# An audio tower on eight cores: the last steps of the later units' norms move from VectorE to GpSimd

## What was changed

For norms "a" (before the first attention) of pairs 2 and 3, "c", "d" and "f" of units 2 to 4, and "r" of pairs 0 to 2, VectorE still makes sum, centring and Newton round, and GpSimd makes the rest: the product with the root, for "d" also the product with gamma and the sum that makes h2. That is 20 operations on 94 x 256 elements (2 + 3 + 9 + 3 + 3) that were VectorE's. GpSimd's steps are plain products and sums of two tensors, so the constant factor that VectorE's three-operand form applied goes into the bias of ScalarE's exponential, and the sign into the centring. Each such norm has a centred tile and a small tile of its own. The ring of gate rows that come by DMA has 8 places instead of 12. The orders of all four engines and the counts of FILLS are laid anew.

```diff
-GATES = 12
+GATES = 8
...
+NORMED = {"a": ["hn0"], "c": ["hn1"], "d": ["dg", "dn", "h2"], "f": ["hn2"], "r": ["hn3"]}
+NORMED_BY_POOL = {"a": (2, PAIRS), "c": (2, PAIRS + 1), "d": (2, PAIRS + 1), "f": (2, PAIRS + 1), "r": (0, PAIRS - 1)}
+NORMED_BY_VECTOR = {"a": 0, "c": 0, "d": 0, "f": 0, "r": PAIRS - 1}
...
-kept:1.0 h1b:3 x:3.0 x:3.1 x:3.2 keep:1 x:3.3 x:3.4 x:3.5 x:3.6 x:3.7 kept:1.1 x:3.8 x:3.9 x:3.10 x:3.11 residual:0
...
+hc:2 h1b:2 x:2.0 x:2.1 x:2.2 kept:0.0 keep:0 x:2.3 x:2.4 x:2.5 x:2.6 x:2.7 x:2.8 x:2.9 kept:0.1 x:2.10 x:2.11 ha:3
+x:2.12 x:2.13 x:2.14 x:2.15 kept:0.2 hd:2 he:2 sq:3 kept:0.3 kept:0.4 hf:2 sc:3 gains:1 rests:1.0 rests:1.1 f1:3
+kept:0.5 kept:0.6 h1b:3 f2:3 hc:3 kept:0.7 x:3.0 x:3.1 keep:1 x:3.2 x:3.3 hr:0 x:3.4 x:3.5 x:3.6 x:3.7 x:3.8 x:3.9
+kept:1.0 residual:0 x:3.10 x:3.11 x:3.12 x:3.13 x:3.14 x:3.15 hd:3 kept:1.1 kept:1.2 he:3 kept:1.3 kept:1.4 hf:3
+gains:2 rests:2.0 kept:1.5 rests:2.1 kept:1.6 kept:1.7 h1b:4 hc:4 x:4.0 x:4.1 hr:1 x:4.2 x:4.3 x:4.4 x:4.5 kept:2.0
+x:4.6 keep:2 x:4.7 x:4.8 x:4.9 x:4.10 x:4.11 x:4.12 x:4.13 x:4.14 kept:2.1 x:4.15 kept:2.2 kept:2.3 hd:4 he:4 hf:4
...
+        cen_of = {x: sb(f"cen_{x}", [TP, 4, D]) for x in NORMED}
+        lnt_of = {x: sb(f"lnt_{x}", [TP, 4, 4]) for x in NORMED}
...
+        def by_pool(tag, n):
+            return tag in NORMED and n in range(*NORMED_BY_POOL[tag])
+
+        def normed(tag, name, n):
+            return (pool_y if by_pool(tag, n) else dve_y)[tag].of(name, n)
+
+        def norm_parts(tag, n):
+            return (cen_of[tag], lnt_of[tag]) if by_pool(tag, n) else (cen, lnt)
...
-                        sp.wait_ge(*pool_f.of(f"hp{e + GATES if e + GATES < E else e}", n - 1))
+                        sp.wait_ge(*pool_f.of(f"hp{e + (E - 1 - e) // GATES * GATES}", n - 1))
...
+                if by_pool(tag, i):
+                    act.activation(y, y, ACT.Exp, bias=eps[0:TP, 2:3], scale=-0.5).then_inc(*steps.step("root"))
+                    act.wait_ge(*steps.of("root", i))
+                    act.activation(t, y, ACT.Square, scale=1.0 / -ROOT_SCALE[tag]).then_inc(*steps.step("square"))
+                else:
...
+            def scaled_by_root(tag, name, src, dst, n):
+                root = lnt_of[tag][:, 2, :].unsqueeze(2).broadcast_to([TP, 4, D])
+                pool.tensor_tensor(dst[:], src[:], root, ALU.mult).then_inc(*pool_y[tag].step(name))
+
+            def normed_tok(i):
+
+                pool.wait_ge(*dve_a.of("a_root", i))
+                scaled_by_root("a", "hn0", cen_of["a"], hn0, i)
+
+            def normed_h1(n):
+
+                pool.wait_ge(*dve_f.of("c_root", n))
+                scaled_by_root("c", "hn1", cen_of["c"], hn1, n)
+
+            def gained_mixture(n):
+
+                pool.wait_ge(*dve_f.of("d_cen", n))
+                pool.tensor_tensor(mn[:], cen_of["d"][:], ln_gb[:, 0, :].unsqueeze(1).broadcast_to([TP, 4, D]), ALU.mult)\
+                    .then_inc(*pool_y["d"].step("dg"))
+
+            def added_mixture(n):
+
+                pool.wait_ge(*dve_f.of("d_root", n))
+                pool.wait_ge(*pool_y["d"].of("dg", n))
+                scaled_by_root("d", "dn", mn, mn, n)
+                pool.wait_ge(*pool_y["d"].of("dn", n))
+                pool.wait_ge(*pool_f.of("h1b", n))
+                pool.wait_ge(*pool_k.of("h2k", n - 2))
+                pool.tensor_tensor(h2[:], mn[:], h1[:], ALU.add).then_inc(*pool_y["d"].step("h2"))
+
+            def normed_h2(n):
+
+                pool.wait_ge(*dve_f.of("f_root", n))
+                scaled_by_root("f", "hn2", cen_of["f"], hn2, n)
+
+            def normed_h3(i):
+
+                pool.wait_ge(*dve_b.of("r_root", i))
+                scaled_by_root("r", "hn3", cen_of["r"], hn3, i)
+
             def residual(i):
 
...
+                c, l = norm_parts(tag, i)
+                if by_pool(tag, i) and by_pool(tag, i - 1):
+                    dve.wait_ge(*pool_y[tag].of(NORMED[tag][-1], i - 1))
+                dve.tensor_reduce(l[:, 0, rows], src[:, rows], AX_X, ALU.add).then_inc(*steps.step(f"{tag}_sum"))
...
+                if by_pool(tag, i):
+                    dve.scalar_tensor_tensor(c[:, rows], over(l[:, 0, rows]), 1.0 / D, src[:, rows], ALU.mult, ALU.subtract)\
+                       .then_inc(*steps.step(f"{tag}_cen"))
+                else:
+                    dve.scalar_tensor_tensor(c[:, rows], over(l[:, 0, rows]), -1.0 / D, src[:, rows], ALU.mult, ALU.add)\
+                       .then_inc(*steps.step(f"{tag}_cen"))
...
+                if by_pool("d", n):
+                    centre(my, hn2, "d", n, dve_f, rows=rows)
+                else:
+                    centre(my, hn2, "d", n, dve_f, with_gamma, rows=rows)
+                    dve.wait_ge(*dve_y["d"].of("dg", n))
+                    dve.scalar_tensor_tensor(mn[:, rows], mn[:, rows], ROOT_SCALE["d"], over(lnt[:, 2, rows]), ALU.mult, ALU.mult)\
+                       .then_inc(*dve_y["d"].step("dn"))
+                    fill()
+                    dve.wait_ge(*dve_y["d"].of("dn", n))
+                    dve.wait_ge(*pool_f.of("h1b", n))
+                    dve.tensor_tensor(h2[:, rows], mn[:, rows], h1[:, rows], ALU.add).then_inc(*dve_y["d"].step("h2"))
                 fill()
-                dve.wait_ge(*dve_f.of("dn", n))
-                dve.wait_ge(*pool_f.of("h1b", n))
-                if n > 1:
-                    dve.wait_ge(*pool_k.of("h2k", n - 2))
-                dve.tensor_tensor(h2[:, rows], mn[:, rows], h1[:, rows], ALU.add).then_inc(*dve_f.step("h2"))
...
+                dve.wait_ge(*normed("d", "h2", n))
                 centre(h2, hn2, "f", n, dve_f, rows=rows)
-                dve.scalar_tensor_tensor(hn2[:, rows], cen[:, rows], ROOT_SCALE["f"], over(lnt[:, 2, rows]), ALU.mult, ALU.mult).then_inc(*dve_f.step("hn2"))
+                if not by_pool("f", n):
+                    dve.scalar_tensor_tensor(hn2[:, rows], cen[:, rows], ROOT_SCALE["f"], over(lnt[:, 2, rows]), ALU.mult, ALU.mult)\
+                       .then_inc(*dve_y["f"].step("hn2"))
 
```

More of the change, by code:

```diff
@@ L158 @@
 POOL_PARTS_FIRST = ["rk1", "rk2"]
-DVE_TOK = ln_steps("a") + ["hn0"]
+DVE_TOK = ln_steps("a")
 SCALED = ["qr", "qw", "qkp", "self"]
@@ L221 @@
 PE_ORDER = """
[L222 to L256, removed]
@@ L257 @@
-ffz0:3 ffz1:3 spread:3 ffo:3 ffT:3
+tok:0.0 idle:3.7 tok:0.1 idle:3.8 tok:0.2 idle:3.14 tok:0.3 idle:3.3 wc:0.0 tok:0.4 idle:3.8 tok:0.5 idle:3.59
+tok:0.12 idle:3.6 tok:0.13 idle:3.13 tok:1.0 idle:3.7 tok:1.1 v0:0 idle:3.16 tok:1.2 idle:3.14 tok:1.3 wc:0.1 idle:3.4
+tok:1.4 idle:3.7 rows:0.0 rows:0.1 tok:1.5 rows:0.2 idle:3.8 a:0.0 rows:0.3 a:0.1 rows:0.4 a:0.2 a:0.3 rows:0.5
+rows:0.6 a:0.4 tok:1.12 a:0.5 tok:1.13 a:0.6 rows:0.7 a:0.7 a:0.8 a:0.9 y0T:0 tok:2.0 a:0.10 yn0T:0 tok:2.1 a:0.11
+proj0:0 tok:2.2 a:0.12 tok:2.3 a:0.13 hn1T:0 a:0.14 gate:0 a:0.15 tok:2.4 a:0.16 a:0.17 gT:0 idle:3.6 x:0.0 y0T:1
@@ new lines @@
+x:0.1 yn0T:1 tok:2.5 x:0.2 proj0:1 x:0.3 x:0.4 x:0.5 x:0.6 hn1T:1 x:0.7 rows:1.0 x:0.8 gate:1 x:0.9 x:0.10 x:0.11
+rows:1.1 x:0.12 x:0.13 x:0.14 gT:1 x:0.15 rows:1.2 busy:0.7 x:0.17 x:1.0 moeT:0 x:1.1 x:1.2 x:1.3 rows:1.3 x:1.4 x:1.5
+rows:1.4 tok:2.12 x:1.6 x:1.7 x:1.8 rows:1.5 busy:0.13 hn2T:0 busy:0.3 rows:1.6 busy:0.2 qk1:0 x:1.9 x:1.10 rows:1.7
+x:1.11 x:1.12 busy:0.9 v0:1 x:1.13 x:1.14 tok:2.13 x:1.15 a:1.0 busy:0.4 x:1.17 moeT:1 a:1.1 a:1.2 fheads:0 a:1.3
+a:1.4 score:0.0 busy:0.3 a:1.5 busy:0.6 hn2T:1 a:1.6 a:1.7 qk1:1 a:1.8 score:0.1 busy:0.8 a:1.9 busy:0.6 a:1.10
@@ new lines @@
+busy:0.8 a:1.11 score:0.2 a:1.12 score:0.3 busy:0.17 a:1.13 a:1.14 fheads:1 a:1.15 a:1.16 busy:0.3 score:0.4 busy:0.23
+score:0.5 a:1.17 idle:3.16 score:0.6 idle:3.11 score:0.7 idle:3.17 y0T:2 idle:3.17 yn0T:2 idle:3.6 proj0:2 rows:2.0
+rows:2.1 idle:3.7 rows:2.2 idle:3.34 hn1T:2 rows:2.3 idle:3.4 gate:2 idle:3.8 rows:2.4 idle:3.29 gT:2 idle:3.7 tok:3.0
+rows:2.5 rows:2.6 x:2.0 x:2.1 tok:3.1 x:2.2 rows:2.7 tok:3.2 v0:2 x:2.3 x:2.4 tok:3.3 val:0.0 x:2.5 x:2.6 tok:3.4
+busy:0.18 val:0.1 x:2.7 tok:3.5 x:2.8 x:2.9 x:2.10 x:2.11 x:2.12 x:2.13 x:2.14 tok:3.12 a:2.0 tok:3.13 x:2.15 busy:0.6
@@ new lines @@
+v1:0 a:2.1 x:2.17 val:0.2 moeT:2 a:2.2 a:2.3 val:0.3 a:2.4 busy:0.22 a:2.5 val:0.4 a:2.6 a:2.7 busy:0.15 a:2.8 hn2T:2
+busy:0.12 qk1:2 a:2.9 busy:0.2 a:2.10 a:2.11 val:0.5 a:2.12 val:0.6 a:2.13 val:0.7 busy:0.1 a:2.14 a:2.15 val:0.8
+a:2.16 a:2.17 val:0.9 idle:3.23 y0T:3 idle:3.1 heads:1 val:0.10 yn0T:3 score:1.0 score:1.1 val:0.11 proj0:3 score:1.2
+val:0.12 score:1.3 score:1.4 score:1.5 rows:3.0 val:0.13 hn1T:3 rows:3.1 rows:3.2 gate:3 score:1.6 rows:3.3 score:1.7
+val:0.14 rows:3.4 val:0.15 rows:3.5 gT:3 val:0.16 y1T:0 rows:3.6 x:3.0 x:3.1 yn1T:0 rows:3.7 proj1:0 x:3.2 v0:3 x:3.3
@@ new lines @@
+x:3.4 x:3.5 v1:1 busy:0.4 h3T:0 x:3.6 busy:0.24 route:0 x:3.7 ffz0:0 x:3.8 x:3.9 x:3.10 x:3.11 ffz1:0 x:3.12 x:3.13
+x:3.14 x:3.15 a:3.0 a:3.1 busy:0.1 x:3.17 ffo:0 ffT:0 moeT:3 a:3.2 busy:0.7 val:1.0 busy:0.16 val:1.1 a:3.3 a:3.4
```

(44 more changed lines are left out.)

116 lines of the change are left out of this document (57 added, 59 removed), and 12 rows, old and new, of the table FILLS.

## The computation

```python
h = tok(x)                        # 4 tanh layers, then a convolution over time with stride 2
h = h + attn0(layernorm(h))       # causal, 32 heads of 2
n = layernorm(h)                  # "c"
y = n + moe(n)                    # 16 experts, top 2
h = h + layernorm(y)*gamma + beta # "d"; h1 + this is h2
h = h + attn1(layernorm(h))       # "f"; 8 heads of 8, keeps the top 56 keys of each row
n = layernorm(h)                  # "r"
h = h + n + chosen_tokens_ffn(n)

def layernorm(x, eps=1e-05):
    m = mean(x, axis=-1); v = var(x, axis=-1)
    return (x - m) / sqrt(v + eps)
```

## Where the time went without the edit

| | before |
|---|---|
| timed, slowest core | 614.88 us |
| profiled execution's own time | 614.92 us |
| its span in the profile (slowest core) | 612.2 us |
| TensorE busy | 518.8 us, 85% |
| VectorE busy | 516.0 us, 84% |
| ScalarE busy | 400.8 us, 65% |
| GpSimd busy | 162.7 us, 27% |
| chain that ended last | PE 47%, DVE 19%, issue 17%, ACT 11%, POOL 2%, DMA 2% |

### Profiler output for the unedited kernel

How to read it: one execution, slowest core, us unless ns; L and a number is a source line. 1 busy time by engine, 2 the same in 40 slices (tenths; PEclk the granted TensorE clock), 3 DMA queues, 4 the chain that set the end, 5 groups by cost and what they waited for, 6 DMA issues and landing times.

```text
span 612.2 us, 17319 instructions; the slowest of 8 cores (607.7 to 612.2 us)
## 1 busy us (share of the span) xinstructions
PE 518.8 (85%) x5000; PEld 348.2 (57%) x5000; DVE 516.0 (84%) x2514; ACT 400.8 (65%) x1004; POOL 162.7 (27%) x200
## 2 busy tenths in 40 slices
...
DVE  4362445369979999999999999999799999999976
...
POOL 3010055503216505231552141033704200200100
...
## 3 DMA queue, kind: packets, MB, share of 16 engines
...
## 4 chain that ended last, share of the span: by engine, by line
PE 47%; DVE 19%; issue 17%; ACT 11%; POOL 2%; DMA 2%; SPq 0%; DVEq 0%; POOLq 0%; ACTq 0%
PE ps_s L1188 11%; DVE w_s L2066 7%; PE ps_s L907 5%; DVE m L2061 5%; PE ps_y L921 4%; PE ps_s L790 3%; PE ps_y L1194 3%; PE ps_y L818 2%; PE ps_s L799 2%; POOL hp L1658 2%; DMA hg<-gT 2%; PE ps_vx L672 1%; DVE m L2049 1%; ACT w_s L1474 1%; DVE hr L2118 1%
## 5 line engine op out<-in xcount | busy, mean ns | idle before, releaser
L2066 DVE MATCH_REPLACE8 w_s<-m,w_s 128x188 f32<-128x188 f32 x672 | 220.3, 335 | 0.0
L2061 DVE MAX8 m<-w_s 128x8 f32<-128x188 f32 x576 | 166.8, 339 | 0.0
L1188 PE MATMUL ps_s<-still 128*128 128x256 bf16 x849 | 108.1, 282 | 0.0
L1188 PEld LDWEIGHTS ps_s<-still 128*128 128x128 bf16 x849 | 84.6, 101 | 15.5 <-issue 3.2
L1658 POOL TENSOR_TENSOR hp<-hr,hg 128x376 f32<-128x376 f32 (+1 forms) x80 | 65.9, 836 | 96.6 <-ACT hr L1383 63.8
L1663 POOL TENSOR_TENSOR e_s<-e_s,w_s 128x564 f32<-128x564 f32 x31 | 42.7, 1382 | 127.1 <-ACT w_s L1474 127.1
L1346 ACT ACTIVATE e<-ps_s 128x992 f32<-128x992 f32 x64 | 62.7, 994 | 5.8 <-PE ps_y L822 3.6
L907 PE MATMUL ps_s<-hn1T,pack_up 128*128 128x376 f32 (+1 forms) x160 | 58.3, 476 | 2.5 <-ACT w_s L1452 1.7
L1482 ACT COPY pt<-ps_u 128x380 f32<-128x380 f32 x64 | 30.7, 480 | 37.6 <-PE ps_u L1089 37.1
L2066 DVE MATCH_VALUE_LOAD w_s<-m,w_s 128x8 f32 x672 | 51.2, 76 | 2.5 <-ACT e_s L1462 2.4
L1383 ACT ACTIVATE hr<-ps_s,pack_down 128x376 f32<-128x376 f32 (+1 forms) x80 | 39.2, 512 | 14.6 <-PE ps_s L907 11.7
(11 more groups left out here) (370 smaller groups left out, 932.7 us busy)
## 6 DMA issues: line engine op xcount, KB each, us to landing
...
```

Of the source, the lines that this page charges most:

```text
L1188: pe.matmul(bank(b)[:, 0:STAND_IN], still[:, 0:P], still[:], start=True, stop=True)
L2061: dve.max(m8[:, k, t, :], w_s[:, k, t, :]).then_inc(*dve_t.step(f"k{k}r{r}m{t}"))
L2066: dve.match_replace(w_s[:, k, t, :], m8[:, k, t, :], w_s[:, k, t, :], NEG)\
```

## Forecast, written ahead of the run

VectorE was taken as the bound from 199 us on. The sum was 614.9 - 7.2 (work off VectorE's path) + 1 (given back) = 608.7 us, put at 608.5 us, range 602 to 617 us.

## Measured

The edit hardly moved the run time (+0.49%).

The changed kernel takes 619.38 us (median of 20 runs, 614.53 to 622.43) beside 615.52 us for the kernel before (20 runs, 612.82 to 618.95). The ratio is 1.0049, with a 95% interval of 1.0029 to 1.0070: a small loss, where 608.5 us had been forecast. The profiled execution took 618.79 us.

The account below looks back on a forecast made before the run.

Parts of the forecast that it names:

- VectorE bounds the kernel; what leaves it shortens the kernel: From 199 us on VectorE is the bound; 20 operations leave it, 8.3 us in all, about 7.2 us on the path.
- GpSimd pays about 723 ns each, 14.5 us in all, and has the room: GpSimd takes the 20 operations of 94 x 256 at about 723 ns each, 14.5 us, and has room for them.
- One microsecond given back: Norm "d" waits 0.7 us more per unit for GpSimd, mostly hidden; shorter gate ring makes experts slightly later; 1 us for both.
- The orders laid anew may add or take a few us: The newly laid engine orders may shift the time a few us either way; likeliest case put at 608.5 us.
- The strongest way to the other side: A norm's step behind GpSimd's gate-row waits comes late, VectorE runs out of rounds three times: plus 12, about 620 us.

## Looking back

### Why the prediction was wrong

**Main cause.** The changed kernel is slower (619.4 beside 615.5 us, ratio 1.0049) because in two units GpSimd operations on two tensors (the kept-score differences of the second attention) hold up VectorE's centring of h2: it takes 2.50 and 2.08 us instead of 0.41. In unit 2 ScalarE stands behind that centring, TensorE behind ScalarE for 2.44 us, and then TensorE's clock is halved for 3 to 17 us on every core. With four GpSimd operations moved elsewhere in its order, and nothing else changed, the kernel took 608.9 us (ratio 0.9891). With one GpSimd product that nobody reads put into that kernel, at the place in unit 2, the centring took 1.69 us and the kernel 616.3 us (ratio 1.0017).

**VectorE bounds the kernel; what leaves it shortens the kernel: right.** VectorE's busy time fell by 7.7 us (516.0 to 508.3) where 8.3 us had been priced, at 408 to 414 ns for each of 20 operations. That is no clean measure of the price, since held operations count as busy in both kernels; with the four GpSimd operations moved it was 504.7 us. A gain is there once the hold is gone: 608.9 us. That this lies so near the forecast of 608.5 us is luck in part: it is made of 620.9 us for the new orders without the move and 12 us less with the move, and neither number was in the sum.

**GpSimd pays about 723 ns each, 14.5 us in all, and has the room: price a little high, room wrongly judged.** It paid 608 to 610 ns for each of the fourteen products with the root and 723 to 727 ns for the other six, 12.9 us in all, and its busy time grew by 11.5 us. But room was counted as busy time alone. What mattered was which operation of GpSimd is under way when VectorE wants to centre.

**One microsecond given back: this is the step that failed.** The sum allowed 0.7 us more for GpSimd's two steps in norm "d" per unit, mostly hidden, and a little for the ring. It had no term for VectorE's own operation being held, for ScalarE and TensorE standing in their orders behind it, or for the clock. These together are 9.7 us, nearly all of the distance between 608.5 and 619.4 us: the kernel takes 1.0049 of the time before with the two holds and 0.9891 without them, and 0.9963 with only the one in unit 3. In unit 3 no standstill of TensorE over 2 us followed at once, and it still cost 4.4 us; VectorE's wait for the next unit's mixture was 3.7 instead of 1.1 us there, but no run shows how much of the 4.4 us that is. That VectorE can be held could be seen before the change: in the kernel before, one of its products with the root took 1.13 instead of 0.42 us under an expert product of GpSimd.

The Trainium skill, "SBUF — State Buffer", section "Who interferes with whom", says that a VectorE instruction with two inputs in SBUF contends with a GpSimd instruction that reads SBUF, and that the second to issue blocks until the first is done. The traces agree that they contend: the centring reads the sums and h2 and takes 2.09 and 1.67 us too long under GpSimd's differences in the changed kernel, and a VectorE sum with one input (0.39 us) that begins while GpSimd is at work is not held. On the order they differ: each time the centring waited not only for the difference that was under way (to 227.21 and 340.11 us) but also for a second one that began after it, and ended at 228.83 and 341.73 us.

**"The orders laid anew may add or take a few us": too small.** On the orders of before, with GpSimd's steps put in by hand, the moved norms took 631.6 us (ratio 1.0267), where the norms end later and what stands behind them waits; a part of that is my own placing of six selection rounds per unit. The new orders with the norms left on VectorE took 620.9 us (ratio 1.0102). In these runs only the two together gain, and only without the hold.

**The strongest way to the other side: near in time, wrong mechanism.** It had a norm's step stand in GpSimd's order behind an expert product that waits for gate rows, for about 620 us. (Its added 12 us were read from a wait of 4.6 us, three times over; that makes 13.8, and the 4.6 us were already those of two operations.) The time came out there by luck, but no such thing is in the trace: GpSimd's wait for gate rows fell from 24.2 to 15.9 us, and the kernel before with the ring of 8 places alone took 614.5 us (ratio 0.9985). What came late was VectorE's centring, held by GpSimd's operations.

**What stays open.** Four cores of the changed kernel also have a low clock between 84 and 96 us, in a stretch whose order was laid anew; the kernel of 608.9 us has it too on seven of eight, and the kernel before on none. VectorE also waits about 3 us more than before between 150 and 215 us in both. Neither was tried; both are in the 608.9 us.
